# A selective scan whose VectorE keeps only products and scans: delta*u in PSUM, B broadcast by DMA, gate on GpSimd, residual on TensorE

## The edit

B is written to HBM together with C and broadcast by a DMA of its own into four buffers `bs`; the three-part split, the selector matrices and TensorE's broadcast of B are gone. GpSimd still computes delta*u, now at pair 5 and not at pair 6; ScalarE copies it to PSUM (`pD`) at pair 2 of the step that uses it. VectorE reads B from SBUF and delta*u from PSUM and writes the product to PSUM (`pX`). ScalarE copies the pair sums from PSUM to `yp`, and GpSimd gates them. TensorE adds the residual with an identity matmul ahead of the transposes, and ScalarE copies the result to `ytile`. GpSimd no longer adds the two states of pairs 0 and 1; TensorE sums them all.

```diff
-    ADDED = (0,1)
+    BS = 4
-        pB = ctx.enter_context(nc.psum_tensor("pB", [P, 2, 2 * TOK], F32))
+        pX = ctx.enter_context(nc.psum_tensor("pX", [P, 2 * TOK], F32))
+        pD = ctx.enter_context(nc.psum_tensor("pD", [P, HALVES, TOK], F32))
...
+            def broadcast(k, s, j):
+                wait_apart(s_bmul, 2 * (PAIRS * s + j - BS + 1))
+                if j == 0:
+                    wait_apart(s_written, 16 * (s + 1))
+                sp.dma_start(bs[:, j % BS, :], across(k, 2 * j)).then_inc(s_bs[j % BS], 16)
                 wait_apart(s_hc, 2 * (PAIRS * s + j - CS + 1))
-                if j == 0:
-                    wait_apart(s_cw, 16 * (s + 1))
+                sp.dma_start(cs[:, j % CS, :], across(k, N + 2 * j)).then_inc(s_cs[j % CS], 16)
...
             def tail_back(s, dts_read, g, t):
+                nc.tensor.matmul(pM[:, 1, :], ident[:, :], xres[:, g % 2, :, :].rearrange("p s c -> p (s c)"),
+                                 start=True, stop=False)
                 for r in range(SEQS):
-                    last = nc.tensor.transpose(pM[:, 1, r * C:(r + 1) * C], ot[:, r * W:(r + 1) * W],
-                                               ident[:, :])
+                    last = nc.tensor.matmul(pM[:, 1, r * C:(r + 1) * C], ot[:, r * W:(r + 1) * W], ident[:, :],
+                                            start=False, stop=(r == SEQS - 1), is_transpose=True)
...
-                terms = 1 if j in ADDED else 2
-            def broadcast(k, s, j):                      # TensorE
-                for n in range(2):
-                    last = nc.tensor.matmul(pB[:, j % 2, n * TOK:(n + 1) * TOK], pick[:, 2 * j + n, :],
-                                            bc[:, g, :], start=True, stop=True)
...
# ScalarE
-            def split_high(k, s):  ...                   # three copies
-            def split_mid(k, s):   ...                   # two copies
+            def copy_rows(k, s):
+                act.activation(proj[:, :], pM[0:XP, 1, :], ACT.Copy).then_inc(s_rows, 1)
+            def du_copy(k, s):
+                for h in range(HALVES):
+                    act.wait_ge(s_du, 2 * s + 1 + h)
+                    ge(act, s_bmul, 2 * PAIRS * s - 1 + h)
+                    act.activation(pD[:, h, :], du[:, h, :], ACT.Copy).then_inc(s_dup, 1)
+            def sums_copy(s):
+                act.wait_ge(s_red, PAIRS * (s + 1))
+                ge(act, s_gate, 2 * s)
+                for h in range(HALVES):
+                    act.activation(yp[:, h, :], pY[:, h, :], ACT.Copy).then_inc(s_ycopy, 1)
+            def out_back(g, t):
+                act.activation(ytile[:, :, :], pM[:, 1, :].rearrange("p (s c) -> p s c", s=SEQS),
+                               ACT.Copy).then_inc(s_add, 1)
                 for j in range(PAIRS):
                     decays(k, s, j)
...
+                    if j == 2:
+                        du_copy(k, s)
+                    if j == 1 and before == 2 and output_of(k, i) is not None:
+                        out_back(*output_of(k, i))
+                    if j == 3 and before:
+                        sums_copy(s - 1)
...
# VectorE
-            def split_rest(k, s):  ...
-            def split_low(k, s):   ...
-            def gate(k, s):        ...
-            def add_residual(g, t): ...
             def multiply_b(k, s, j, h):
...
-                nc.vector.tensor_tensor(pB[:, 1 - held if h == 0 else held, :].rearrange("p (n t) -> p n t", n=2),
-                                        pB[:, held, :].rearrange("p (n t) -> p n t", n=2),
-                                        du[:, g, h, :].unsqueeze(1).to_broadcast([P, 2, TOK]),
+                nc.vector.tensor_tensor(pX[:, :].rearrange("p (n t) -> p n t", n=2),
+                                        bs[:, j % BS, :].rearrange("p (n t) -> p n t", n=2),
+                                        pD[:, h, :].unsqueeze(1).to_broadcast([P, 2, TOK]),
                                         ALU.mult).then_inc(s_bmul, 1)
...
# GpSimd
-                if added:
-                    ...                                  # two sums of 128 x 512 at pairs 0 and 1
+            def gate(k, s):
+                for h in range(HALVES):
+                    pool.wait_ge(s_ycopy, 2 * s + 1 + h)
+                    pool.tensor_tensor(yd[:, h, :], yp[:, h, :], sres[:, k % 2, h, :], ALU.mult).then_inc(s_gate, 1)
                     multiply_c(k, s, j)
-                    if j == 6 and has_front:
+                    if j == 1 and before:
+                        gate((k - 1) % TURN, s - 1)
+                    if j == 5 and has_front:
                         deltas((k + 1) % TURN, s + 1)
```

More of the change, by code:

```diff
@@ L904, in selective_scan_layers @@
     HCS = 6
+    BS = 4
     CS = 4
[L906 removed]
     BC = 2 * N
[L908 to L909 removed]
+    XP = BC + R
     PAD = DCONV - 1
[L911 removed]
+    LOADS = 16 * LAYERS * (2 + DCONV + HALVES * 4 + 1 + 3)
     with ExitStack() as ctx:
@@ L940, in selective_scan_layers @@
         delta = sb("delta", [P, 2, HALVES, SEQS, W])
[L941 to L944, removed]
+        du = sb("du", [P, HALVES, TOK])
+        proj = sb("proj", [XP, TOK])
         zabs = sb("zabs", [P, HALVES, TOK])
@@ L954, in selective_scan_layers @@
         cs = sb("cs", [P, CS, 2 * TOK])
-        crow = sb("crow", [BC, TOK])
+        bs = sb("bs", [P, BS, 2 * TOK])
+        yp = sb("yp", [P, HALVES, TOK])
         yd = sb("yd", [P, HALVES, TOK])
@@ L989, in selective_scan_layers @@
         s_du = sem("s_du_ready")
-        s_bps = sem("s_B_broadcast")
-        s_crow = sem("s_C_rows_copied")
+        s_dup = sem("s_du_in_psum")
         s_passed = sem("s_store_queue_waits_passed")
-        s_cw = sem("s_C_rows_written")
+        s_written = sem("s_B_and_C_rows_written")
+        s_bs = [sem(f"s_B_broadcast{n}") for n in range(BS)]
         s_cs = [sem(f"s_C_broadcast{n}") for n in range(CS)]
@@ L1003, in selective_scan_layers @@
         s_ocopy = sem("s_out_copied")
-        s_oT = sem("s_out_transposed")
-        s_add = sem("s_residual_added")
+        s_oT = sem("s_out_transposed_and_added")
+        s_add = sem("s_output_in_sbuf")
         def ge(eng, s, value):
@@ L1066, in _ @@
                     part = slice(h * P, (h + 1) * P)
-                    for copy in range(3):
-                        load(wx[:, l, h, copy * BC:(copy + 1) * BC], w_x[l, part, R:R + BC])
-                    load(wx[:, l, h, DT0:XP], w_x[l, part, 0:R])
+                    load(wx[:, l, h, 0:BC], w_x[l, part, R:R + BC])
+                    load(wx[:, l, h, BC:XP], w_x[l, part, 0:R])
                     load(wout[:, l, h, :], w_out[l, part, :])
                     load(nega[:, l, h, :], w_alog[l, part, :])
-                load(wdt[DT0:XP, l, :], w_dt[l, :, :])
+                load(wdt[BC:XP, l, :], w_dt[l, :, :])
                 for dst, src in ((cbias, b_conv), (dtbias, b_dt), (skip, w_skip)):
@@ L1092, in wait_apart, with write_rows, across @@
                     sp.sem_inc(s_passed, 1)
[L1094 to L1098, removed]
+            def write_rows(k, s):
+                wait_apart(s_rows, s + 1)
+                sp.dma_start(bcrows[k % 2], proj[0:BC, :]).then_inc(s_written, 16)
+            def across(k, row):
+                pair = bcrows[k % 2, row:row + 2, :].rearrange("(o n) t -> o (n t)", o=1)
+                return pair.to_broadcast([P, 2 * TOK])
+            def broadcast(k, s, j):
[3 more added lines that the diff above has]
+                sp.dma_start(bs[:, j % BS, :], across(k, 2 * j)).then_inc(s_bs[j % BS], 16)
                 wait_apart(s_hc, 2 * (PAIRS * s + j - CS + 1))
-                if j == 0:
-                    wait_apart(s_cw, 16 * (s + 1))
-                pair = crows[k % 2, 2 * j:2 * j + 2, :].rearrange("(o n) t -> o (n t)", o=1)
-                sp.dma_start(cs[:, j % CS, :], pair.to_broadcast([P, 2 * TOK])).then_inc(s_cs[j % CS], 16)
+                sp.dma_start(cs[:, j % CS, :], across(k, N + 2 * j)).then_inc(s_cs[j % CS], 16)
             def move(k, t, first, last):
@@ L1121, in turn @@
                     for j in range(PAIRS):
-                        broadcast_c(k, s, j)
+                        broadcast(k, s, j)
                         if j == 3:
@@ L1184, in front_dt @@
                 pe.wait_ge(s_silu, 4 * s + 4)
[L1185 to L1190, removed]
+                pe.wait_ge(s_rows, s + 1)
+                for h in range(HALVES):
+                    nc.tensor.matmul(pM[:, h, :], wdt[BC:XP, l, h * P:(h + 1) * P], proj[BC:XP, :],
+                                     start=True, stop=True).then_inc(s_dt, 1)
             def tail_project(k, s, front):
@@ L1219, in reduce @@
                                          start=True, stop=False)
-                terms = 1 if j in ADDED else 2
                 buf, _ = place(k, j, HCS)
                 for h in range(HALVES):
-                    for n in range(terms):
+                    for n in range(2):
```

(79 more changed lines are left out.)

85 lines of the change are left out of this document (28 added, 57 removed).

## What the kernel has to compute

```python
deltaA  = jnp.exp(jnp.einsum('btd,dn->btdn', delta, A))          # n = 16 states
deltaBu = jnp.einsum('btd,btn->btdn', delta * u, Bm)
def step(h, xs):
    dA, dBu, c = xs
    h = dA * h + dBu
    return (h, jnp.einsum('bdn,bn->bd', h, c))
y = ys + u * Dp
return y * jax.nn.silu(res) @ ow
...
x = x + _L1_conv_ref(_gn(x), ...)     # two such blocks, then the residual
```

## Baseline

| what | value |
|---|---|
| median time | 28529.65 us |
| the profiled execution, its time and span | 28524.47 us, 28522.7 us |
| VectorE busy, whole span | 66% |
| 14500 to 28000 us (scan layer only): VectorE busy | 13186.21 of 13500 us |
| same stretch: TensorE, GpSimd, ScalarE busy | 10930.36, 10417.70, 7289.71 us |
| same stretch: DMA engines' mean busy share, GB/s | 0.23, 76 |
| 16000 to 28000 us: VectorE L1420 (rest<-pM,bc), x196 | 132.6 us |
| 16000 to 28000 us: VectorE L1467 (ytile<-pM,xres), x98 | 66.7 us |

### Profiler output for the unedited kernel

How to read it: one execution, slowest core, us unless ns; L and a number is a source line. 1 busy time by engine, 2 the same in 40 slices (tenths; PEclk the granted TensorE clock), 3 DMA queues, 4 the chain that set the end, 5 groups by cost and what they waited for, 6 DMA issues and landing times. The chain is left out here.

```text
span 28522.7 us, 241429 instructions
## 1 busy us (share of the span) xinstructions
PE 21818.3 (76%) x73020; PEld 9880.2 (35%) x73020; DVE 18802.5 (66%) x12035; ACT 9746.8 (34%) x16393; POOL 20877.2 (73%) x15388
## 2 busy tenths in 40 slices
PE   2477777777777777768888888788887888888887
PEld 1243334433443333333333333333333333333333
DVE  1223322332223222229999999999999999999999
ACT  0001110111011100015555555555555555555555
POOL 0577767776777677767777777777777777777777
PEclk6788988898889888889999999999999999999999
DMA  1334433444344433332222222222222222222222
GB/s 58 93 116 128 139 118 116 124 139 122 117 120 139 123 111 111 111 98 75 76 76 76 77 75 77 75 77 76 76 77 75 76 75 77 74 78 75 77 75 72
DMA packets 1276968, 2674.85 MB, mean 94 GB/s; under 512 B 204656, under 2 KB 665472, under 8 KB 1275904
## 3 DMA queue, kind: packets, MB, share of 16 engines
q1 hardware_dynamic: 833536, 1454.23, 15.3%
q0 software_dynamic: 442368, 1208.55, 14.2%
HBM read 2452.00 MB, written 209.98 MB: 93 GB/s over the span
## 5 line engine op out<-in xcount | busy, mean ns | idle before, releaser
L1527 POOL TENSOR_TENSOR hc<-hc,cs 128x1024 f32<-128x1024 f32 x4096 | 9625.0, 2355 | 3586.5 <-DVE hc L1450 3560.8
L347 POOL DMA_INDIRECT got<-corners_scratch,icur x9216 | 8769.4, 952 | 3925.8 <-issue 3889.9
L1450 DVE TENSOR_TENSOR_SCAN hc<-decay,pB 128x1024 f32<-128x1024 f32 x4096 | 9359.4, 2285 | 132.6
L1224 PE MATMUL pY<-hc,ident 128*128 128x512 f32 x14336 | 7427.1, 664 | 0.0
L826 DVE TENSOR_TENSOR weighted<-got,pW 128x4608 f32<-128x4608 f32 x512 | 2534.9, 4951 | 5585.8 <-DMA got<-corners_scratch,icur 5412.3
L1359 ACT ACTIVATE decay<-delta,nega 128x508 f32<-128x508 f32 x8192 | 5112.3, 707 | 1538.9 <-POOL delta L1513 1514.3
L1437 DVE TENSOR_TENSOR pB<-pB,du 128x1024 f32<-128x1024 f32 x4096 | 5044.7, 1232 | 241.3 <-POOL du L1517 108.1
L457 PE MATMUL pT<-ident,weighted 128*128 128x128 f32 x18432 | 2709.6, 319 | 2546.6 <-DVE weighted L826 2546.3
L1224 PEld LDWEIGHTS pY<-hc,ident 128*128 128x128 f32 x14336 | 3111.4, 217 | 3591.1 <-issue 3379.6
L481 PE MATMUL pC<-st,wc 128*64 128x512 f32 x18432 | 4301.5, 609 | 0.0
L613 ACT ACTIVATE st<-pT 128x512 f32<-128x512 f32 x2292 | 933.0, 503 | 8336.6 <-PE pT L457 8336.6
(11 more groups left out here) (156 smaller groups left out, 12402.1 us busy)
## 6 DMA issues: line engine op xcount, KB each, us to landing
cs<-crows_scratch SPq DMA_DIRECT2D x2048, 512.0 KB, 3.6
got<-corners_scratch,icur POOLq DMA_INDIRECT x9216
xs<-x SPq DMA_DIRECT2D x128, 512.0 KB, 6.1
corners_scratch<-xn SPq DMA_DIRECT2D x128, 512.0 KB
corners_scratch<-xn SPq DMA_DIRECT2D x128, 508.0 KB
xc<-x SPq DMA_DIRECT2D x128, 256.0 KB
x_scratch<-yo SPq DMA_DIRECT2D x128, 256.0 KB, 2.5
xin<-x_scratch SPq DMA_DIRECT2D x128, 256.0 KB, 4.2
```

What stands on the lines that cost most here:

```text
L347: pool.indirect_dma_start(out=got[:, n % 2, gk, :], out_offset=None, in_=table, in_offset=bass.IndirectOffsetOnAxis(ap=icur[:, n * GK + gk ...
L1224: last = nc.tensor.matmul(pY[:, h, :], ident[:, :], hc[:, buf, h, n * TOK:(n + 1) * TOK], start=False, stop=(j == PAIRS - 1 and n == terms ...
L1450: nc.vector.tensor_tensor_scan(hc[:, buf, h, :], decay[:, j % DECAYS, h, :, :, :].rearrange("p n s w -> p (n s w)"), pB[:, 1 - held if h = ...
L1527: pool.tensor_tensor(hc[:, buf, h, :], hc[:, buf, h, :], cs[:, j % CS, :], ALU.mult).then_inc(s_mc if added else s_hc, 1)
```

## A guess before measuring

VectorE's instruction list was taken to bound the scan layer: 4.1 us saved less 0.2 us of new waiting gives 3.9 us x 256 steps = 1000 us, so 27,530 us, put at 27,560 for small new waits; range 27,430 to 27,900.

## Measured

The edit saved 2.7% of the run time.

| | before | after |
|---|---|---|
| median time | 28529.39 us | 27759.61 us (27756.15 to 27762.23, 4 runs) |
| ratio to before, 95% interval | | 0.973, 0.9718 to 0.9742 |
| profiled execution, its time's span | 28522.7 us | 27759.0 us |
| one step of the scan layer | 61.2 us | 58.2 us |

The change gains 770 us. The forecast was 27,560 us in a range of 27,430 to 27,900: the time lies inside, but 200 us of the forecast gain did not come.

What follows compares the result with a forecast made beforehand.

Steps and rivals of the forecast that it cites:

- VectorE is the limit, the other engines have slack: Scan layer: VectorE 98% busy, scans and products 56.3 of 61.2 us; other engines count only if they make VectorE wait.
- Four jobs and the old wait: VectorE, per step: jobs of 3.95 us and the 0.40 us wait for delta*u go, counted 4.1 us after overlap.
- The new wait for the copy of delta*u to PSUM: ScalarE's copy, behind three groups of decays, ends near 20053.5 to 20054.5, product due 20054.4; 0.2 us waiting per step.
- The DMA that now broadcasts B beside the one for C costs nothing: Large transfers double, but each lands in 3.6 us, asked for about three pairs (21 us) ahead; nothing added.
- The way in which the kernel could have become slower: A pair's two 512 KB broadcasts slow each other, every pair waits 1 us more; 29,580 us; slower given 0.05.

## Afterwards

### Why the prediction was right, and by how much it was off

The main cause of the outcome is that VectorE's own list of instructions sets the length of a step, and the change took four jobs off it: the last part of the three-part split (1.67 us), the gate (1.26), the first subtraction of the split (0.68) and the residual (0.34), 3.95 us of a step of 61.2. With everything else of the change kept and four dummy jobs of the same shapes put back on VectorE alone, the kernel took 28,625 us, 866 us above the change's 27,760 and above the 28,529 of before.

**VectorE is the limit, the other engines have slack: right.** Its products and scans kept their length (1.23 and 2.29 us), and it stayed 97% busy. That nearly all its idle time before was a few tens of ns between instructions was said too strongly: 0.40 of 1.42 us per step was the wait named after delta*u. That the page's chain of waits after the change names GpSimd first is no sign of a new limit; the dummy jobs on VectorE alone cost 3.4 us per step of their 3.95, while GpSimd's products kept their 2.36 us.

**Four jobs and the old wait were counted at 4.1 us per step: somewhat too much.** The records of the jobs overlap their neighbours by 0.42 us in all, not by 0.25, so their 3.95 us were worth 3.53. The 0.40 us wait for delta*u, which I took as a gain in full, was worth 0.29. The rest of it, 0.9 us once in eight steps, falls at the turn of the loop and only bears GpSimd's name: with delta*u made a pair earlier in the kernel before, and nothing else changed, the wait for it went and 22.1 us of gaps at 23 turns stayed. That kernel gained 37 us, 0.15 us per step, as its fetch of the norm also took 0.11 us per step longer, which in the kernel with the change it does not.

**The new wait for the copy of delta*u to PSUM was put at 0.2 us per step: this step failed.** The profile puts 0.69 us per step down to it (137.3 us in 197.6 steps), of which 0.59 are its own and nearly all the rest belongs to the loop's turn, told below. I had laid ScalarE's jobs end to end, three groups of decays and one to three copies, and found them done about when VectorE needs them. That is right for most steps: five of eight show no wait. It left out that the jobs ahead of the copy can wait too. Once in eight steps ScalarE's normalisation stood 2.8 us for a value that VectorE fetches at the head of the same step, and then VectorE stood 3.9 us for the copy behind it. Fetching that value one step earlier brought 27,652 us, 107 us less; moving the copy ahead of those jobs brought 27,612 us, 147 us less, and no wait for it was left.

**A wait at the loop's turn was not in the sum.** At the first product of each turn of eight steps VectorE stands 1.4 to 1.95 us in the kernel with the change (43.0 us in 24 turns), and about 2 us with the copy moved ahead (49.0 us in 24 turns, some 60 us over the 256 steps). The kernel before has 0.9 us there. With the copy moved ahead the profile names nothing that the product waits for, but the traces show what comes with it. Ahead of every one of these products, a packet of the instruction queue starts; in the kernel with the change it is 2.07 to 2.75 us ahead, in the kernel before 2.06 to 2.19 us. From 20283 to 20285 us of the kernel with the change, for the product at 20285.29, the DMA view has (packets, MB, share):

```profile
q14 instruction: 1, 0.01, 1.8%
```

Where the loop is left and not repeated there is no such packet between 27262 and 27269.5 us, and next to no wait:

```profile
27269.45 1.23 DVE L1416 TENSOR_TENSOR pX<-bs,pD 128x1024 f32<-128x1024 f32 x1 [0.19 <-ACT pD L1302]
```

The Trainium skill, on the page "Runtime: NRT & Kernel Launch", section "Instruction fetch mechanics", says that a taken branch to a page outside the fetched window stalls the engine until it is fetched. The traces agree, with 1.4 to 1.95 us where the loop repeats against 0.19 us where it is left; no run here changed the loop itself. The wait is longer than before as the packet starts later against VectorE's work: some 1.2 us ahead of the end of the last scan before the turn in the kernel before, and 0.25 us in the middle case in the kernel with the change. Why it does stays open.

**The DMA that now broadcasts B beside the one for C costs nothing: right.** The transfers land in 3.9 and 3.7 us, were asked for three pairs ahead, and VectorE's waits name no DMA. The way in which the kernel could have become slower did not come about.

In numbers, per step: forecast 3.9 us, measured 3.0. Of the 0.9 missing, 0.39 is the copy's own wait beyond the 0.2, 0.17 the overlap of records, 0.11 the part of the old wait that was the loop's turn, 0.11 the growth of the wait at the turn, and about 0.16 lies in many gaps of at most 0.15 us, whose cause was not looked for; the slightly shorter product gives 0.06 back.

**What the prediction did not see at all** is why the parts of the change belong together. The largest of the four jobs, 1.67 us for 32x512 elements, was for the most part not work: with one operand moved to PSUM a dummy job of the same shape took 0.69 us, and the kernel with the dummies was 0.82% faster. In these runs a VectorE product or subtraction with both operands in SBUF and a GpSimd product do not run at the same time. Now that B comes by DMA it lies in SBUF, and delta*u must not. With delta*u left in SBUF and the copy saved, the kernel took 29,843 us, 2083 us more than the change and 4.6% more than before: VectorE's product grew from 1.23 to 1.74 us and GpSimd's from 2.36 to 3.17. The copy that costs 0.59 us of waiting per step saves over 7.

### What to carry to other kernels

When one engine is over 95% busy, price a change by what leaves or joins that engine's list, then look for the one wait that the new order puts in front of it; lay out every job ahead of the new one together with what each of them waits for, above all what it waits for from the busy engine itself. The name beside a wait is what ended last, and the wait can be there without it, as at the turn of the loop here. Compare the mean time of an instruction with others of the same length: one that takes over twice as long is probably waiting, here for GpSimd. Where VectorE and GpSimd both work on large SBUF tiles, give each VectorE instruction at most one SBUF operand, even if that needs a copy to PSUM by an engine with room.

### What the runs showed of the hardware

VectorE and GpSimd excluded each other when a VectorE product or subtraction read two SBUF operands while GpSimd multiplied from SBUF. The runs show it three ways: 1674 against 689 ns for one job with its operand in SBUF or PSUM; products of 1.23 us that become 2.16 us behind GpSimd, and GpSimd's of 2.35 us that become 3.40 us behind VectorE; and a whole step of 65.8 us, the sum of both engines' work (64.9 us) and not the longer of the two. The Trainium skill says the same on its page "SBUF — State Buffer", section "Who interferes with whom": a VectorE instruction with two SBUF inputs contends with a GpSimd instruction that reads SBUF, the shared ports are an exclusive lock, and one with at most one SBUF input, outside the modes that use two ports, does not contend. The traces agree, to within 0.2 us in the rows shown.

A copy of 2 elements per partition from SBUF to SBUF on VectorE took 1.16 us on average, up to 2.2 us in the rows shown, in the kernel of before with delta*u made earlier, where GpSimd's products ran, and 0.14 us in the kernel after, where in the turn shown it fell between two of them (the next one starts at 20222.1). The same section counts plain copies, where their operands meet certain conditions, among the instructions that can take the shared ports; the copy that ended 0.05 us after GpSimd's product agrees.

A turn of the loop with a body of eight steps cost VectorE 0.85 to 1.15 us in the kernel before and 1.4 to 1.95 us in the kernel after, between 16000 and 27400 us. In both, a packet of the instruction queue started 2.06 to 2.75 us ahead of the first product of the turn, and where the loop was entered or left there was none, and a gap of at most 0.25 us.
